# A four-layer gated cross-attention model: sorted experts with a longer lead, spread zeroing, two chunks' gathered rows on GpSimd, and another bank for the attention's output

## Chip, cores and metric

The kernel runs on one core of a Trainium2 chip, in one launch. The metric is device time in microseconds (us), from start to end of the execution; lower is better. It is written by hand, engine by engine, with semaphores; no scheduler decides the order.

## The reference

x has 16 batches of 128 tokens of width 128, the context as many. Four layers, each a cross-attention (16 heads of 8) and a feed-forward part of another kind, both behind a layer norm and a gate:

```python
for L in range(4):
    x = x + tanh(g_xattn[L]) * xattn[L](layernorm(x), ctx)
    x = x + tanh(g_ffn[L]) * ffn[L](layernorm(x))

def xattn(q_in, kv):                      # L3 masks keys, all have 16 heads of 8
    q, k, v = heads(q_in @ Wq), heads(kv @ Wk), heads(kv @ Wv)
    return join(softmax(q @ k.T / sqrt(8)) @ v) @ Wo

def ffn0(x):                              # 8 experts, the best 2 of each token
    s = sigmoid(x @ gate_w)
    top, idx = top_k(s, 2)
    w = scatter(idx, top / (sum(top) + 1e-6))
    eo = gelu(x @ up_w[e]) @ down_w[e]    # every e, gelu with erf, 128 -> 512 -> 128
    out = (gelu(x @ sw_up) @ sw_down) * 0.1 + sum_e w[e] * eo[e] * 0.1
    return out / (max(abs(out), over a token) + 1e-6)
...
```

Layer 1's feed-forward is a two-matrix MLP with dequantised weights and silu on its own layer norm, with the residual added; layer 2's is a gated MLP whose intermediate values are rounded to 16 bits by a maximum over the whole tensor; layer 3's is one product of int8 values.

## The kernel before

X stays in SBUF. A **chunk** is four batches; NC = 4. Products are made of float16 high and low halves: `product3` (L812) issues three matmuls (L814, L815, L816), and `low` (L160, recorded as L162) makes a low half.

**Attention** (PE L900, ACT L1434, DVE L1923). One loop over steps n on every engine. The unit is a quarter of a batch b (four heads), 64 in a layer. PE makes the scores of unit n into bank n%2 (L873), DVE takes the row maxima (L1915), and PE starts scores only when the maxima of unit n−2 are there. Five steps behind a batch's start (NT_LAG) PE transposes its maxima into bank 7 (L1015 in layers 2 and 3, L1017 in layers 0 and 1); ACT copies them as high half (NMZ L1452, NHL L1457), DVE makes the low half (NMR or NHL, L162, six steps behind, L_LAG); eight steps behind come the shifted scores (L944, L946), exp on ACT (L1488), the values (L958) into bank 4+b%2, ACT's copy OC (L1495), four transposes into bank 6 (L1007), reciprocal and product ON on DVE (L2009, L2015), the transpose of ON (L1024, bank 7, second quarter), ACT's copy OT (L1464), the output product (L978, bank 7, third quarter) and 21 steps behind (X_LAG) DVE's update of X (L1945). Three tenants share bank 7; semaphores keep them apart (x_done, nm_lo):

```python
if b >= 4 + wait // 4:                       # the transpose of maxima
    pe.wait_ge(x_done, batches0 + b - 3 - wait // 4)
...
pe.wait_ge(nm_lo, batches0 + min(b + 4 + wait // 4, NB))   # the transpose of ON
if b >= 1:
    pe.wait_ge(x_done, batches0 + b)
```

Queries and keys travel through DRAM: SP writes a chunk's projections (put_queries, L477, L479) and stacks a batch's queries by four DMAs (L449) into one of five slots SQ. The first stacks of batches 1 and 3 of a layer are issued on POOL (`first_stacks`, L588), the others on SP.

**Experts of layer 0.** While layer 0's attention runs, POOL makes the low halves of the expert weights, 18 times two instructions (L680, L681), and had before that issued two DMAs that zero xsort (L655). POOL scatters every token's row twice into xsort by its place (32 DMAs, L687). Then 46 blocks of 128 rows (two halves of 23), each of one expert; groups of up to four blocks are loaded (SP, L510) and stored to ysort (SP, L518). For a block PE transposes (L1159, a group at a time, 3 blocks ahead), reads the expert's number from a table (value_load, L1169), makes the up products (12 matmuls into bank j%3, `sorted_up`, L1166) one block ahead of the down products (12, `sorted_down`, L1179); ACT makes four gelus (L1554), DVE the two halves (`sorted_split`, L2169: L2175 and L162), ACT copies a group's output (L1564). The up product of block m waits until block m−3 has its gelu. POOL then gathers, 8 DMAs for each chunk (L698): chunks 0 and 1 from the first half of ysort while the loop runs, chunk 2 and 3 when all is stored. DVE weights and adds the rows (`gathered`, L1893, eight operations at L1900), normalises by the largest value and updates X (`expert_update`, L1880), makes the statistics (L1904), the inverse root (L1793) and the normalised rows (`normed`, L1870) for the next attention: for chunk 0 and 1 behind the loop, one after the other with PE's transposes (L848), ACT's high half (L1412), DVE's low half (L1850), the queries and their halves (L1393, L1728); for chunk 2 and 3 inside attention(1), at units 9 and 20. POOL adds layer 1's output bias to X before its first update (residual_bias L660, add_bias L668).

## Time and profile before

| | |
|---|---|
| median of 3 runs | 891.47 us (890.07 to 891.88) |
| profiled execution | 890.19 us, span of its instructions 888.5 us |
| mean granted TensorE clock | 0.899 |
| busy: PE, DVE, ACT, POOL | 635.8, 627.2, 452.3, 306.2 us |
| moved by DMA | 59.40 MB in 105688 packets |

The rows further below are from the profiled execution. A timeline row gives start and length in us, engine, line, operation, output<-inputs and, in brackets, how long the engine sat idle before and what ended that. SPq is SP's queue issuing DMAs, PEld TensorE's weight load. A windows row gives the stretch and its length in us, then for PE, PEld, DVE, ACT and POOL the busy us and, in brackets, the instructions, then the granted clock as a share, the DMA engines' busy share and GB/s. A waits row gives who waited for whom, the us in total, the times and the longest in us. The DMA table gives what was moved, how often, KB each and us to landing. In the diff, the parts named `values` and transposes are PE's, `hi_part` and `query_sums` ACT's, the low half's step and the last piece DVE's.

### The profile page before, as it was taken

To read this page: it belongs to the slowest core of one execution; us is meant where nothing else is said; L and a number is where in the kernel's file an instruction comes from. 1 tells how busy PE (TensorE), PEld (TensorE's weight loads), DVE (VectorE), ACT (ScalarE), POOL (GpSimd) and SP (SyncE) were. 2 spreads that over 40 slices of the span, in tenths; PEclk is the share of its full clock that TensorE was granted. 3 is DMA by queue.
4 is the path that set the end of the run, shared out by engine and by line. 5 is a ranking of instruction groups with operands and counts; after the bars stand their busy time and mean duration, and the time that the engine had idled before them with its cause. 6 is when DMAs were issued, how large, how long until landed. Compare 5 with 4: busy or idle time off the path is not lost. (4 is left out here: it accounts for less than half of the span.)

```text
span 888.5 us, 21716 instructions
## 1 busy us (share of the span) xinstructions
PE 635.8 (72%) x7951; PEld 485.7 (55%) x7951; DVE 627.2 (71%) x1646; ACT 452.3 (51%) x895; POOL 306.2 (34%) x390
## 2 busy tenths in 40 slices
PE   0586899638888878436697987799996705588882
PEld 0364677326666655225576765588883204356661
DVE  5895876684454444569888656876758998778977
ACT  2353687534555555213464654266564743156671
POOL 4650085067100330360166745232320200243333
PEclk9997999769899999759898999999999956779995
DMA  6499330113111220131432011133301000213201
GB/s 233 138 286 235 101 87 3 24 34 99 37 28 43 64 75 25 39 94 33 129 95 81 14 24 40 34 81 87 75 11 24 1 0 1 71 48 72 52 9 49
DMA packets 105688, 59.40 MB, mean 67 GB/s; under 512 B 74249, under 2 KB 100786, under 8 KB 105202
## 3 DMA queue, kind: packets, MB, share of 16 engines
q1 hardware_dynamic: 96034, 44.25, 17.8%
q0 software_dynamic: 9552, 13.76, 5.7%
q8 instruction: 68, 1.11, 0.5%
q14 instruction: 34, 0.28, 0.1%
HBM read 38.92 MB, written 24.78 MB: 72 GB/s over the span
## 5 line engine op out<-in xcount | busy, mean ns | idle before, releaser
L1488 ACT ACTIVATE PR<-bank 128x512 f32<-128x512 f32 x256 | 151.6, 594 | 133.5 <-PE bank L946 78.3
L1915 DVE TENSOR_REDUCE NM<-bank 128x4 f32<-128x512 f32 x256 | 172.5, 677 | 32.2 <-PE bank L873 30.6
L873 PE MATMUL bank<-SK,SQ 128*128 128x128 f16 x1024 | 115.4, 229 | 34.5 <-DVE NM L1915 18.7
L944 PE MATMUL bank<-SQ,SK 128*128 128x128 f16 x1024 | 134.0, 222 | 0.2 <-ACT PR L1488 0.2
L814 PE MATMUL bank<-REGION 128*128 128x128 f16 (+1 forms) x432 | 98.2, 234 | 44.6 <-DVE REGION L162 21.3
L873 PEld LDWEIGHTS bank<-SK,SQ 128*128 128x128 f16 x1024 | 83.4, 104 | 58.3 <-DVE NM L1915 21.5
L775 POOL DMA_DIRECT2D SQ<-NMR x128 | 69.8, 548 | 128.4 <-DVE NMR L162 118.3
L1554 ACT ACTIVATE REGION<-bank,BT 128x128 f32<-128x128 f32 x184 | 69.3, 456 | 54.2 <-PE bank L816 54.2
L815 PE MATMUL bank<-REGION 128*128 128x128 f16 (+1 forms) x432 | 96.8, 231 | 0.0
L816 PE MATMUL bank<-REGION 128*128 128x128 f16 (+1 forms) x432 | 96.6, 231 | 0.0
L944 PEld LDWEIGHTS bank<-SQ,SK 128*128 128x128 f16 x1024 | 94.2, 100 | 1.7 <-issue 1.0
L958 PE MATMUL bank<-PR,VAF 128*32 128x128 f32 x2048 | 84.7, 283 | 0.8 <-ACT PR L1488 0.8
L814 PEld LDWEIGHTS bank<-REGION 128*128 128x128 f16 (+1 forms) x432 | 43.2, 100 | 66.3 <-issue 38.9
L2175 DVE TENSOR_SCALAR REGION<-REGION,BT 128x512 f16<-128x512 f32 x46 | 22.6, 492 | 73.9 <-ACT REGION L1554 69.9
L946 PE MATMUL bank<-NHL,SELW 128*128 128x128 f16 x512 | 73.1, 224 | 0.0
L958 PEld LDWEIGHTS bank<-PR,VAF 128*32 128x32 f32 x2048 | 48.3, 110 | 16.9 <-ACT PR L1488 1.8
L946 PEld LDWEIGHTS bank<-NHL,SELW 128*128 128x128 f16 x512 | 51.4, 100 | 0.1
L687 POOL DMA_INDIRECT xsort<-REGION,IDX x32 | 34.9, 1089 | 41.2 <-DVE IDX L2101 31.7
L820 PE MATMUL bank<-WAH 128*128 128x512 f16 x68 | 19.3, 443 | 41.4 <-DVE SCAL L2252 37.6
L815 PEld LDWEIGHTS bank<-REGION 128*128 128x128 f16 (+1 forms) x432 | 43.9, 102 | 5.9 <-issue 0.2
L816 PEld LDWEIGHTS bank<-REGION 128*128 128x128 f16 (+1 forms) x432 | 44.0, 102 | 2.6 <-issue 0.3
L1007 PE MATMUL bank<-ID,OC 128*128 128x128 f32 x256 | 39.5, 277 | 4.9 <-DVE XT L1850 2.6
(363 smaller groups left out, 1526.8 us busy)
## 6 DMA issues: line engine op xcount, KB each, us to landing
SK<-kscr SPq DMA_DIRECT2D x64, 128.0 KB, 2.6
SQ<-qscr SPq DMA_DIRECT2D x224, 32.0 KB, 2.3
kscr<-PJH SPq DMA_DIRECT2D x32, 128.0 KB, 2.4
qscr<-PJH SPq DMA_DIRECT2D x32, 128.0 KB, 2.1
xsort<-q_const_in POOLq DMA_DIRECT2D x2, 1472.0 KB, 14.9
REGION<-xsort SPq DMA_DIRECT2D x10, 256.0 KB, 3.7
ysort<-REGION SPq DMA_DIRECT2D x10, 256.0 KB, 2.4
REGION<-up_w_in SPq DMA_DIRECT2D x3, 768.0 KB, 6.7
```

What stands on the lines that cost most here:

```text
L775: pool.dma_start(SQ[32 * j + 7:32 * j + 12:4, b % SLOTS, j, :], NMR[8 * j:8 * (j + 1), b % 4, :]).then_inc(max_in[j][b % 2], 16)
L814: pe.matmul(dst, wh, xh, start=start, stop=False)
L815: pe.matmul(dst, wh, xl, start=False, stop=False)
L816: return pe.matmul(dst, wl, xh, start=False, stop=stop)
L873: mm = pe.matmul(dst[:, cols], SQ[:, slot, j, cols], SK[:, slot, cols], start=L != 2, stop=True)
L944: mm = pe.matmul(dst[:, cols], SK[:, slot, cols], SQ[:, slot, j, cols], start=L != 2, stop=L in NEAR)
L946: mm = pe.matmul(dst[:, cols], SELW[:, NG * j + g, :], NHL[:, b % 2, :], start=False, stop=True)
L958: mm = pe.matmul(bank[4 + b % 2][32 * g:32 * (g + 1), P * j:P * (j + 1)], VAF[:, at:at + 32], PR[:, j, P * g:P * (g + 1)], start=True, sto ...
L1007: mm = pe.transpose(bank[6][:, P * j:P * (j + 1)], OC[:, b % 2, P * j:P * (j + 1)], ID[:])
L1488: act.activation(PR[:, m % 4, :], bank[2 + m % 2][:], ACT.Exp, scale=float(DK) ** -0.5).then_inc(exp_done, 1)
L1554: ins = act.activation(GS[:, j % RING, w], bank[j % RING][:, w], ACT.Gelu, bias=BT[:, j, i:i + 1], scale=BT[:, j, NI:NI + 1])
L1915: ins = dve.tensor_reduce(to, bank[n % 2][:].rearrange("p (g t) -> p g t", g=NG), AX.X, ALU.max, negate=True)
```

## The change

1. Experts: up products are made two blocks ahead (UP_LEAD), the transposes of a group four (LEAD). The vector work on chunks 0 and 1 (sum, update, statistics, root, normalised rows) stands behind the splits of blocks 35 to 38 and 39, 41, 43, 44; chunk 0's transposes, queries and halves in blocks 39 to 42. Behind the loop remain chunk 1's.
2. The zeroing of xsort becomes 16 DMAs of 184 KB, one behind each of the first 16 low halves on POOL.
3. Chunks 2 and 3: POOL multiplies the gathered rows by their weights and adds them (`summed`), the third before it gathers the fourth; DVE waits for that (x_pre) at the same units.
4. Layer 1's first stacks of batches 1 and 3 move from POOL to SP (FIRSTS). `stacked` and its counts follow.
5. Attention, every layer: the transpose of ON and the output product go into bank 4+(b+1)%2, and the waits follow: the transpose of maxima waits for the low half of the batch before, the transpose of ON for ACT's copy OC of batch b+1 (oc_cp b+2, a count), the first values of a batch for the update of X three batches back. DVE makes the low half a step later.

```diff
-LEAD = 3
+LEAD = 4
+UP_LEAD = 2
+FIRSTS = (0, 2, 3)
...
+def firsts(L):
+    return sum(layer <= L for layer in FIRSTS)
 def stacked(L, b):
...
-    return 80 * (L * per_layer + b // SLOTS + 1) - 64 * (L + 1) * (slot in FIRST)
+    return 80 * (L * per_layer + b // SLOTS + 1) - 64 * firsts(L) * (slot in FIRST)
...
                     store_group(q)
+                    if q == len(GROUPS) - 2:
+                        put_queries(1, 0)
...
                 if L == 1:
                     sorted_rows()
-                put_queries(L, 0)
+                else:
+                    put_queries(L, 0)
...
-                for b in (0, 2):
+                for b in (0, 2) if L in FIRSTS else range(BC):
                     stack_queries(sp, L, b, stack_in[b % SLOTS])
...
-            for rows in xsort:
-                zeros = a["q_const"][1:2, :].to_broadcast((BLOCKS * P * P * 2 // (NG * CT), NG * CT))
-                pool.dma_start(rows.rearrange("r d -> (r d)").bitcast(F16).rearrange("(o t) -> o t", t=NG * CT), zeros
-                               ).then_inc(scr_rest, 16)
...
                     pool.tensor_tensor(lo[:, e, :], raw[:, e, :], hi[:, e, :], ALU.subtract).then_inc(moe_lo, 1)
+                    if 2 * e + i < 2 * 8:
+                        h, part = divmod(2 * e + i, 8)
+                        n = BLOCKS * P // 8
+                        rows = xsort[h][n * part:n * (part + 1)].rearrange("r d -> (r d)").bitcast(F16)
+                        zeros = a["q_const"][1:2, :].to_broadcast((n * P * 2 // (NG * CT), NG * CT))
+                        pool.dma_start(rows.rearrange("(o t) -> o t", t=NG * CT), zeros).then_inc(scr_rest, 16)
...
-            pool.wait_ge(scr_rest, 64)
+            pool.wait_ge(scr_rest, 32 + 16 * 16)
...
+            def summed(c):
+                pool.wait_ge(y_in[c], 16 * EXPERTS_OF * BC)
+                pool.wait_ge(route, 5)
+                pool.wait_ge(bias_add, c + 1)
+                for k in range(EXPERTS_OF):
+                    for i in range(BC):
+                        row, b = gathered_rows(c, k)[:, P * i:P * (i + 1)], BC * c + i
+                        ins = pool.tensor_scalar(row, row, WK[:, k, b:b + 1], 1.0, ALU.mult, ALU.mult)
+                order(ins)
+                order(pool.tensor_tensor(expert_sum(c), expert_sum(c), gathered_rows(c, 0), ALU.add))
+                pool.tensor_tensor(expert_sum(c), expert_sum(c), gathered_rows(c, 1), ALU.add).then_inc(x_pre, 1)
             gather(2)
-            first_stacks(1)
+            summed(2)
             gather(3)
+            summed(3)
...
+                    if j == 0 and b >= 3:
+                        pe.wait_ge(x_done, batches0 + b - 2)
...
-                        pe.matmul(bank[7][:, 2 * P:3 * P], OT[:, b % 2, :], WO[:, L, :], start=True, stop=True
+                        pe.matmul(bank[4 + (b + 1) % 2][:, 0:P], OT[:, b % 2, :], WO[:, L, :], start=True, stop=True
...
-                        if b >= 4 + wait // 4:
-                            pe.wait_ge(x_done, batches0 + b - 3 - wait // 4)
+                        if b >= 1:
+                            pe.wait_ge(nm_lo, batches0 + b)
...
-                        pe.wait_ge(nm_lo, batches0 + min(b + 4 + wait // 4, NB))
-                        if b >= 1:
-                            pe.wait_ge(x_done, batches0 + b)
-                        pe.transpose(bank[7][:, P:2 * P], ON[:, b % 2, :], ID[:]).then_inc(ot_done, 1)
+                        pe.wait_ge(oc_cp, batches0 + min(b + 2, NB))
+                        pe.transpose(bank[4 + (b + 1) % 2][:, P:2 * P], ON[:, b % 2, :], ID[:]).then_inc(ot_done, 1)
...
-                e = {0: sorted_up(0)}
+                e = {j: sorted_up(j) for j in range(UP_LEAD)}
...
-                    if j + 1 < 2 * BLOCKS:
-                        e[j + 1] = sorted_up(j + 1)
+                    if j + UP_LEAD < 2 * BLOCKS:
+                        e[j + UP_LEAD] = sorted_up(j + UP_LEAD)
                     sorted_down(j, e.pop(j))
...
+                    if j == 39:
+                        transposes(1, 0, bank[6])
+                    if j == 41:
+                        pe.wait_ge(bias_add, NC)
+                        queries(1, 0, bank[7])
+                transposes(1, 1, bank[6])
+                pe.wait_ge(p_sum, query_job(1, 0) + 1)
+                queries(1, 1, bank[7])
...
+                    if j == 40:
+                        hi_part(2, 0, bank[6])
+                    if j == 42:
+                        query_sums(1, 0, bank[7])
...
-                    b = due(n, L_LAG)
+                    b = due(n, L_LAG + 1)
...
                         if n == at:
-                            gathered(c)
+                            dve.wait_ge(x_pre, c - 1)
...
+                    for c, at in ((0, (35, 36, 37, 38)), (1, (39, 41, 43, 44))):
+                        if j == at[0]:
+                            gathered(c)
+                        if j == at[1]:
+                            expert_update(c)
+                        if j == at[2]:
+                            chunk_stats(c)
+                        if j == at[3]:
+                            inverse_root(MV, slice(BC * c, BC * (c + 1)))
+                            for b in range(BC * c, BC * (c + 1)):
+                                normed(1, b)
```

DVE at the end of the expert blocks. Before (L2175 and L162 are a block's split, L1900 is `gathered`, L1884 to L1889 `expert_update`, L1776 the statistics):

```order
L2175 TENSOR_SCALAR REGION<-REGION,BT 128x512
L162 SCALAR_TENSOR_TENSOR REGION<-REGION,BT 128x512
L1900 SCALAR_TENSOR_TENSOR PR<-XT,WK,PR 128x128 x8
L1884 TENSOR_REDUCE SMALL<-PR 128x4
L1885 TENSOR_SCALAR SMALL<-SMALL 128x4
...
L1889 SCALAR_TENSOR_TENSOR X<-PR,SMALL,X 128x128 x4
L1776 BN_STATS ST<-X 128x6 x4
```

After the change (the same functions have the lines L2205 and L163, L1930, L1914 to L1919; L2196 is the low half of a group's input):

```order
L2205 TENSOR_SCALAR REGION<-REGION,BT 128x512
L163 SCALAR_TENSOR_TENSOR REGION<-REGION,BT 128x512
L2196 TENSOR_TENSOR REGION<-bank,REGION 128x512
L1930 SCALAR_TENSOR_TENSOR PR<-XT,WK,PR 128x128 x8
L2205 TENSOR_SCALAR REGION<-REGION,BT 128x512
L163 SCALAR_TENSOR_TENSOR REGION<-REGION,BT 128x512
L1914 TENSOR_REDUCE SMALL<-PR 128x4
...
L1919 SCALAR_TENSOR_TENSOR X<-PR,SMALL,X 128x128 x4
```

The sum of chunk 0 and its update now stand between the splits of blocks 35, 36 and 37.

POOL between the scatter and layer 1's bias. Before:

```order
L687 DMA xsort<-REGION,IDX 2944x128 x32
L698 DMA XT<-ysort,IDX 128x128 x8
L698 DMA REGION<-ysort,IDX 128x128 x16
L449 DMA SQ<-qscr 32x4x128 x8
L698 DMA REGION<-ysort,IDX 128x128 x8
L660 TENSOR_SCALAR GBO<-ROWS,TG 128x128
L668 TENSOR_TENSOR X<-X,GBO 128x512 x2
```

After:

```order
L710 DMA REGION<-ysort,IDX 128x128 x16
L728 TENSOR_SCALAR REGION<-REGION,WK 128x128 x8
L730 TENSOR_TENSOR REGION<-REGION 128x512
L731 TENSOR_TENSOR REGION<-REGION 128x512
L710 DMA REGION<-ysort,IDX 128x128 x8
...
L666 TENSOR_SCALAR GBO<-ROWS,TG 128x128
L674 TENSOR_TENSOR X<-X,GBO 128x512 x2
```

The third chunk's sum stands ahead of the fourth's gather, and the fourth's ahead of the bias; the stacks are gone from here.

## Rows read from the trace of the kernel before

**Rows 1.** Windows view: stages of the span, each engine's busy time in it.
```profile
84.00:150.00 66.00, 59.98 (x973) 49.46 (x971) 50.39 (x130) 51.23 (x105) 33.98 (x37) 0.99 0.27 74
221.00:363.80 142.80, 116.41 (x1170) 86.90 (x1170) 66.53 (x112) 82.62 (x210) 19.63 (x20) 0.96 0.16 45
363.80:394.00 30.20, 6.54 (x28) 3.02 (x29) 19.09 (x78) 4.55 (x7) 17.34 (x22) 0.51 0.24 64
394.00:440.00 46.00, 31.16 (x460) 24.78 (x459) 41.83 (x122) 17.52 (x34) 8.82 (x11) 0.91 0.31 90
440.00:520.00 80.00, 69.73 (x1041) 56.70 (x1038) 57.91 (x144) 47.05 (x98) 45.75 (x33) 0.94 0.24 61
559.00:676.00 117.00, 105.44 (x1739) 89.89 (x1736) 82.88 (x227) 62.71 (x128) 34.91 (x64) 1.00 0.23 56
783.00:867.00 84.00, 70.48 (x1121) 54.77 (x1119) 69.79 (x226) 57.07 (x119) 32.65 (x59) 0.97 0.21 48
```

**Rows 2.** Waits view, DVE, whole span.
```profile
DVE NM L1915 <- PE bank L873: 30.6, 43, 6.4
DVE NMR L162 <- ACT NMZ L1452: 23.1, 26, 2.1
DVE NHL L162 <- ACT NHL L1457: 22.5, 26, 2.0
```

**Rows 3.** Timelines of POOL, PE, DVE (idle before in brackets), and the DMA table.
```profile
59.89 1.27 POOL L655 DMA_DIRECT2D xsort<-q_const_in  x2
...
80.17 0.61 PE L873 MATMUL bank<-SK,SQ 128*128 128x128 f16 x4 [6.08 <-DMA SQ<-qscr]
...
80.82 0.69 DVE L1915 TENSOR_REDUCE NM<-bank 128x4 f32<-128x512 f32 x1 [6.43 <-PE bank L873]
...
xsort<-q_const_in POOLq DMA_DIRECT2D x2, 1472.0 KB, 14.9
```

**Rows 4.** Waits of PE from 221 to 363.8, and timeline of the last blocks.
```profile
PE bank L814 <- DVE REGION L162: 2.9, 6, 0.9
...
359.71 0.10 PEld L814 LDWEIGHTS bank<-REGION 128*128 x1 [0.76 <-issue]
...
363.89 0.23 PE L814 MATMUL bank<-REGION 128*128 x1 [1.79 <-DVE REGION L162]
```

**Rows 5.** Timelines of DVE and PE behind the experts.
```profile
363.67 2.31 DVE L1900 SCALAR_TENSOR_TENSOR PR<-XT,WK,PR 128x128 f32<-128x128 f32 x8
...
371.69 1.11 DVE L1874 TENSOR_SCALAR REGION<-X,MV,RSTD 128x128 f32<-128x128 f32 x4
...
388.28 1.12 PE L848 MATMUL bank<-ID,REGION 128*128 128x128 f32 x4 [11.38 <-DVE REGION L1874]
...
393.87 1.03 PE L873 MATMUL bank<-SK,SQ 128*128 128x128 f16 x8 [1.54 <-ACT PJ L1393]
```

**Rows 6.** Timelines of POOL and DVE around layer 1's start; landing of gathered rows.
```profile
368.52 0.94 POOL L698 DMA_INDIRECT REGION<-ysort,IDX  x1 [46.08 <-DMA ysort<-REGION]
...
377.27 0.95 POOL L698 DMA_INDIRECT REGION<-ysort,IDX  x1 [0.30 <-issue]
...
397.03 0.39 POOL L660 TENSOR_SCALAR GBO<-ROWS,TG 128x128 f32<-128x128 f32 x1
397.51 2.49 POOL L668 TENSOR_TENSOR X<-X,GBO 128x512 f32<-128x512 f32 x2
...
DMA to landing us min/median/max: 2.2/2.5/4.3
...
403.85 2.30 DVE L1900 SCALAR_TENSOR_TENSOR REGION<-REGION,WK 128x128 f32<-128x128 f32 x8
...
424.75 1.78 DVE L1900 SCALAR_TENSOR_TENSOR REGION<-REGION,WK 128x128 f32<-128x128 f32 x6
```

**Rows 7.** Timelines of POOL and DVE, first scatter of rows.
```profile
183.25 2.67 POOL L687 DMA_INDIRECT xsort<-REGION,IDX  x1 [0.30 <-issue]
...
182.96 2.11 DVE L2116 TENSOR_TENSOR PR<-PR,EXPERTS 128x1104 f32<-128x1104 f32 x1
```

More of the change, by code:

```diff
@@ L864, in scores @@
                     pe.wait_ge(stack_in[slot], stacked(L, b))
-                    if b in FIRST:
-                        pe.wait_ge(first_in[b // 2], 64 * (L + 1))
+                    if b in FIRST and L in FIRSTS:
+                        pe.wait_ge(first_in[b // 2], 64 * firsts(L))
                 if n >= 2:
@@ L1216, in experts @@
                         routed_bias(BIAS_AT.index(j - 2))
-                for c in range(2):
-                    transposes(1, c, bank[6])
-                    if c == 0:
+                    if j == 39:
+                        transposes(1, 0, bank[6])
+                    if j == 41:
                         pe.wait_ge(bias_add, NC)
-                    else:
-                        pe.wait_ge(p_sum, query_job(1, 0) + 1)
-                    queries(1, c, bank[7])
+                        queries(1, 0, bank[7])
+                transposes(1, 1, bank[6])
+                pe.wait_ge(p_sum, query_job(1, 0) + 1)
+                queries(1, 1, bank[7])
             def quantised_transposes(c, to):
@@ L1463, in attention @@
                             act.wait_ge(y_done, batches0 + b - 1)
-                        act.copy(OT[:, b % 2, :], bank[7][:, P:2 * P]).then_inc(ot_cp, 1)
+                        act.copy(OT[:, b % 2, :], bank[4 + (b + 1) % 2][:, P:2 * P]).then_inc(ot_cp, 1)
                     c = chunk_at(T_STEPS[L], n - 1)
@@ L1583, in experts @@
                         sorted_out(q - 1)
+                    if j == 40:
+                        hi_part(2, 0, bank[6])
+                    if j == 42:
+                        query_sums(1, 0, bank[7])
                 sorted_out(len(GROUPS) - 1)
-                for c in range(2):
-                    hi_part(2, c, bank[6])
-                    query_sums(1, c, bank[7])
+                hi_part(2, 1, bank[6])
+                query_sums(1, 1, bank[7])
             def norm_sums(c, of):
@@ L1944, in attention @@
                             dve.wait_ge(xb_done, NC * L + b // BC + 1)
-                        dve.scalar_tensor_tensor(out=X[:, b, :], in0=bank[7][:, 2 * P:3 * P], scalar=TG[:, L:L + 1],
+                        dve.scalar_tensor_tensor(out=X[:, b, :], in0=bank[4 + (b + 1) % 2][:, 0:P], scalar=TG[:, L:L + 1],
                                                  in1=X[:, b, :], op0=ALU.mult, op1=ALU.add).then_inc(x_done, 1)
```

17 lines of the change are left out of this document (7 added, 10 removed).

## The prediction, made before the changed kernel ran

> **What bounds the kernel now.** I read the span cut into stages first, since the busy shares of the whole say little: TensorE is busy 72% of it, VectorE 71%, and which of them sets the pace changes. In [rows 1] the reader is to compare each stage's length with the busier of PE and DVE. In layer 0's attention (84 to 150) PE is busy 60.0 of 66.0 us, in the sorted experts (221 to 363.8) 116.4 of 142.8, and in the hole behind them (363.8 to 394) nothing is full: PE 6.5 of 30.2, DVE 19.1, clock 0.51. Layer 1's attention is DVE's at first (41.8 of 46.0) and PE's later (69.7 of 80.0), layer 2's is PE's (105.4 of 117.0), layer 3's is shared by both (70.5 and 69.8 of 84.0). Then the waits of the vector queue [rows 2]: besides scores (30.6 us) it waits 22.5 and 23.1 us for ScalarE's copy of the transposed maxima, each time for about 0.9 us. Then, at the places of the edits, the timelines [rows 3 to 6].
>
> **Zeroing in sixteen pieces.** The two transfers of 1472 KB are issued at 59.89 and land after some 15 us; the stacks of queries that are issued behind them come late, and PE stands 6.08 us for them at 80.17, DVE 6.43 us [rows 3]. Nothing fills that gap, and it is on the path: all of it should go. I take 7.5 us for it, since the pipeline limps behind the gap; the bounds are 9.6 (half as much again as DVE's wait) and 3 (the stacks are late for another reason in part). The pieces go between the low halves of the expert weights on POOL. Sixteen issues at 0.64 us (1.27 for two, [rows 3]) are 10 us on POOL, which is busy 34.0 of the 66.0 us in which it does that work [rows 1], so they fit beside TensorE's attention, and the first rows are scattered only at 183 [rows 7]. If the cover were gone they would cost up to 3 us. **−7.5.**
>
> **Attention: output and transpose in the other bank, low half a step later.** No instruction is added or removed. TensorE's transpose of maxima no longer waits for an update of X, and DVE asks for ScalarE's copy one unit later, so the 45.6 us of [rows 2] in NHL and NMR waits should nearly vanish. What that gives is bounded by the idle time of the busier engine: 6.0 us in layer 0, 4.2 + 10.3 in layer 1, 11.6 in layer 2, 13.5 in layer 3 [rows 1], together 45.6 too (by chance). An engine that waits less here will wait more for the other's next result (scores for the maxima, maxima for the scores), because neither is often idle. I take a third: 3, 5, 2 and 5. **−15**, bounds 0 and −45.
>
> **Experts: up products two ahead, layer 1's first chunks in the loop.** TensorE's waits for the split halves are small: 2.9 us in six, and 1.79 us before the last block [rows 4]. They go, 4.7 in the sum below. The rest of the gap in a block is its own weight load behind a register (0.76 us, [rows 4]), which stays. So the loop's period of 3.1 us (142.8 for 46 blocks) hardly shrinks.
> What counts is the hole. Before, DVE starts at 363.67 with the sum of chunk 0's rows, ends the normalised rows at 371.69 + 1.11, and does the same again for chunk 1; PE's transposes start at 388.28 and the first score at 393.87 [rows 5]. After the change both chunks' vector work lies inside blocks 35 to 44, chunk 0's transposes and queries too; behind the loop only chunk 1's transposes, halves and queries stand: 393.87 − 388.28 = 5.6 us. In the loop the moved work isn't free. It is twice 9.1 us and 1.4 us of halves, 19.6 us on DVE, which is busy 66.5 of 142.8 us, so has 1.66 us to spare in a block, 16.6 in ten. It lacks 3 us, and ScalarE and TensorE detour for transposes and queries in blocks 39 to 42. I add 1.7 us for PE's own instructions (1.12 and about 0.6) and 5 us of stalls. The last block, whose down product starts at 363.89 [rows 4] and is over 1.3 us later, at 365.2, then ends at 365.2 − 4.7 + 6.7 = 367.2, and the first score follows 0.5 + 5.6 us on: 373.3 in place of 393.87. **−20.6**; bounds −25 (no stall) and −14 (twice the stall and a chain of chunk 1 slowed by the low clock).
>
> **Third and fourth chunk on GpSimd.** The gather of chunk 2 starts at 368.52, 3.3 us behind the experts' end of 365.2: about 370.5 after the change. Its eight issues take 9.7 us (368.52 to 377.27 + 0.95), the landing 2.5 [rows 6]. Then eight multiplications and two additions: a 128x128 multiplication by a scalar took 0.39 us on POOL, a 128x512 addition 1.25 [rows 6]: 8 x 0.39 + 2 x 1.28 and handovers, 6.0. The sum is ready at 370.5 + 9.7 + 2.5 + 6.0, about 388.8. DVE asks for it at unit 9, which it reached 10.0 us behind the first score (403.85 and 393.87, [rows 5, 6]): 383.3. It stalls 5.5 us there, with the row maxima of unit 9 behind it, for which PE waits at unit 11. In return DVE has 2.3 us less to do for each chunk (eight at 0.29, [rows 5]). Chunk 3's sum follows 18.4 us behind, at 407.2. DVE had reached unit 20 some 30 us behind the first score (424.75 is in the middle of its eight operations, [rows 6]); 373.3 + 30 + 5.5 − 2.3 is 406.5, so little wait is left there; the bias that POOL adds behind it (0.39 + 2.49, [rows 6]) holds X some 1.5 us. **+2.9**, bounds 0 and +8.
> The one slow row on POOL beside a two-input vector operation [rows 7]: a scatter issue of 2.67 us started 0.3 us after DVE's 128x1104 product of 2.11 us began and lasted until it was over; the gather's issues take 0.95 [rows 6]. The Trainium skill ("SBUF — State Buffer", section "SBUF: two separate sides") says that VectorE and GpSimdE share a pair of ports as an exclusive lock, and the loser fully blocks; the trace agrees in this one row. By that rule the ten POOL operations of a chunk would be held up between DVE's two-input operations, and the term above would be nearer its upper end; that is the third rival. The other way, "Trainium Architecture — The Big Picture" (section "The five engines, in one table") has GpSimdE 2x slower than VectorE on streaming elementwise work; by it the sum of a chunk would be an estimated 4.6 us, not 6.0, and the stall 1.4 us shorter; for one multiplication the trace shows 0.39 against 0.29 [rows 5, 6].
> The first stacks of layer 1 leave POOL for SP, which has nothing else there.
>
> **Sum.** −7.5 − 15 − 20.6 + 2.9 = −40.2 us against the profiled execution of 890.19: 850.0. The median of the runs is 891.47, 1.3 above it: 851.3.
>
> **Rivals.**
> 1. The attention edit gives nothing: the waits for ScalarE's copies turn into waits for scores at the same places. For: in layer 2 PE is nearly full, and DVE's waits cost nothing. Against: layers 1 and 3 have 14.5 and 13.5 us in which neither is full. 851.3 + 15 = 866. Chance 0.22.
> 2. The attention edit gives nearly all of the idle there, about 30: PE, not held by X, runs ahead. 851.3 − 15 = 836. Chance 0.15.
> 3. POOL's sums are held by DVE's operations, ten operations a chunk, each held for half of a DVE instruction of some 1 us (L1874's four rows take 1.11, a maximum 0.69, [rows 3, 5]), so 5 us later at unit 9: 856. For: [rows 7]. Against: most of DVE's instructions in that stage have one input in SBUF or none. Chance 0.15.
> 4. It ends slower: the up products two ahead need the third bank, whose gelu has to be over by the time. TensorE's up(j+2) waits for gelu(j−1) instead of up(j+1) for gelu(j−2), so one down product less lies between. If ScalarE's four gelus (with copies between them) end over 4.4 us behind their up product, each block takes 1.2 us more: 46 x 1.2 = 55 against 40 gained, 906. Against: ScalarE is busy 82.6 of 142.8 us [rows 1], 1.8 us a block, and waits for TensorE. Chance 0.03.
> 5. The zeroing pieces only move the contention: the late stacks appear in the first half of layer 0's attention again, and 6 us come back: 857. Chance 0.10. (That it does not do what it says is only possible here: the stack may be late for the queue it lies in, not for the zeroes.)
>
> **Numbers.** My forecast has 0.35; with rivals 3 and 5 beside it the mass lies from 845 to 858. Ends: rivals 2 and 1 with a few us of the other terms, so 836 to 868, with about 0.1 outside on either side. A measurement of this kernel can tell 0.2% (1.8 us) from no change. Only rival 4 ends above that: faster 0.96, same 0.01, slower 0.03.
>
> **What would show it.** Right: no wait of PE on SQ near 80 and layer 0's stages some 7 us earlier; hardly any DVE wait on NHL and NMR; the last block's down product without a wait on the split; the first score of layer 1 some 6 us behind the end of the experts, where it is 29 now; a wait of DVE for POOL of about 5 us at unit 9 of layer 1, and little at unit 20. Wrong: waits of DVE on scores that grow by what NHL and NMR lose (rival 1); PE waits on L1554's successor in every block (rival 4); sums on POOL of over 8 us a chunk (rival 3); SQ waits elsewhere in layer 0 (rival 5); blocks 35 to 44 longer than 3.8 us each on average.

## The result, and the profile after

The changed kernel takes 862.3 us (median of 4 runs, 861.09 to 863.53) against 890.94 us: ratio 0.9678, interval 0.9659 to 0.9698, so 3.2% faster. Its profiled execution took 863.53 us, the span is 861.8 us, the mean granted clock 0.906. Forecast were 851.3 us, with a range of 836 to 868.

Where the time went is best read from marks that both traces have: the starts of DVE's row maxima (the first and last of layer 0, the first of each layer), the first and the last gelu of the sorted blocks, and the end. Lengths in us between two marks, each taken from the timelines of the profiled executions:

| stage | before | after | difference |
|---|---|---|---|
| layer 0's maxima, first to last | 107.2 | 99.6 | −7.6 |
| to the blocks' first gelu | 75.7 | 80.1 | +4.5 |
| to their last gelu | 141.0 | 139.1 | −1.9 |
| to layer 1's first maxima | 32.5 | 12.7 | −19.9 |
| to layer 2's first | 164.3 | 165.2 | +0.9 |
| to layer 3's first | 212.6 | 210.1 | −2.5 |
| to the end | 117.0 | 116.8 | −0.3 |

The windows view of the changed kernel over its own stages; columns as in [rows 1]:

```profile
84.00:138.00 54.00, 50.18 (x808) 41.69 (x807) 42.84 (x111) 42.22 (x89) 33.22 (x42) 0.97 0.41 114
218.00:357.00 139.00, 115.80 (x1165) 86.22 (x1165) 79.87 (x171) 81.02 (x212) 20.04 (x21) 0.96 0.16 44
357.00:369.70 12.70, 5.92 (x38) 4.01 (x39) 6.08 (x20) 3.06 (x6) 2.06 (x3) 0.53 0.30 88
369.70:416.00 46.30, 33.44 (x455) 26.36 (x453) 37.09 (x104) 16.89 (x34) 30.45 (x42) 0.83 0.38 108
416.00:496.00 80.00, 68.31 (x1039) 55.25 (x1037) 59.16 (x145) 45.82 (x98) 45.67 (x33) 0.96 0.24 63
535.00:652.00 117.00, 107.00 (x1748) 90.73 (x1745) 85.17 (x237) 63.67 (x129) 34.78 (x64) 1.00 0.23 56
757.00:841.00 84.00, 71.77 (x1119) 54.91 (x1116) 69.56 (x226) 54.96 (x119) 33.99 (x62) 0.96 0.21 48
```

The hole behind the blocks (third row) is as empty as before, PE 5.9 us of 12.7 at a clock of 0.53, but 17.5 us shorter. In the blocks DVE is busy 79.9 us where it was 66.5. Layer 1's 46 first us still have PE at 33 of 46. Layers 2 and 3 hardly differ from [rows 1].

The waits of DVE and of PE:

```profile
DVE NM L1945 <- PE bank L899: 49.2, 84, 1.7
DVE VAF L1766 <- POOL REGION L731: 4.3, 1, 4.3
DVE NHL L163 <- ACT NHL L1484: 3.0, 2, 1.5
DVE NMR L163 <- ACT NMZ L1479: 1.6, 1, 1.6
...
PE bank L970 <- DVE NHL L163: 17.4, 12, 4.1
PE bank L986 <- DVE X L1975: 11.1, 7, 5.1
PE bank L899 <- DVE NM L1945: 9.2, 16, 2.0
PE bank L899 <- DMA SQ<-qscr: 8.9, 7, 4.9
```

Against [rows 2], the waits for NHL and NMR have gone from 45.6 us to 4.6, as the edit meant; the waits for scores have gone from 30.6 us in 43 places to 49.2 in 84, though the one of 6.4 us near 80 is no longer among them. PE has got waits of 17.4 us for DVE's NHL that it did not have. For X it waited 27.2 us in three places of the attention (in the transposes of maxima and of ON) and waits 11.1 us in one now, at the values. So most of the waiting is moved, not removed.

Behind the blocks, in DVE's, PE's and POOL's timelines (compare [rows 5, 6]):

```profile
361.32 0.75 DVE L163 SCALAR_TENSOR_TENSOR REGION<-REGION,BT 128x512 f16<-128x512 f32 x1
...
362.22 0.28 PE L840 MATMUL bank<-REGION 128*128 x1 [2.52 <-DVE REGION L163]
363.49 1.06 PE L874 MATMUL bank<-ID,REGION 128*128 128x128 f32 x4
369.02 1.03 PE L899 MATMUL bank<-SK,SQ 128*128 128x128 f16 x8 [1.54 <-ACT PJ L1420]
...
367.03 0.95 POOL L710 DMA_INDIRECT REGION<-ysort,IDX  x1 [50.77 <-DMA ysort<-REGION]
...
378.67 2.81 POOL L728 TENSOR_SCALAR REGION<-REGION,WK 128x128 f32<-128x128 f32 x8 [1.87 <-DMA REGION<-ysort,IDX]
...
382.89 1.26 POOL L731 TENSOR_TENSOR REGION<-REGION 128x512 f32<-128x512 f32 x1
...
384.19 0.75 DVE L1766 SCALAR_TENSOR_TENSOR VAF<-bank,DK_,ROWS 128x512 f32<-128x512 f32 x1 [4.32 <-POOL REGION L731]
```

After the last split (361.32) only chunk 1's transposes and queries stand before the first score at 369.02: 5.5 us from 363.49, as [rows 5] gave. The last block's down product still waits for its split, and longer than before: 2.52 us at 362.22, where [rows 4] have 1.79. POOL has chunk 2's sum in 5.5 us (378.67 to 384.15), and DVE waited 4.32 us for it at unit 9.

The 4.5 us that layer 0's end gave back were in no part of the forecast. POOL (first five rows) and DVE (last six) at that place:

```profile
142.77 1.16 POOL L687 TENSOR_TENSOR REGION<-REGION 128x512 f16<-128x512 f32 x1
...
144.50 0.71 POOL L686 TENSOR_SCALAR REGION<-REGION,SC 128x512 f32<-128x512 f32 x1
145.29 1.16 POOL L687 TENSOR_TENSOR REGION<-REGION 128x512 f16<-128x512 f32 x1
...
147.20 1.16 POOL L687 TENSOR_TENSOR REGION<-REGION 128x512 f16<-128x512 f32 x1
...
142.93 1.04 DVE L1827 TENSOR_SCALAR SMALL<-MV 128x12 f32<-128x12 f32 x1
...
144.24 0.49 DVE L1815 TENSOR_TENSOR SMALL<-RSTD 128x12 f32<-128x12 f32 x1
144.76 0.47 DVE L1816 SCALAR_TENSOR_TENSOR SMALL<-SMALL 128x12 f32<-128x12 f32 x1
145.26 0.17 DVE L1817 SCALAR_TENSOR_TENSOR SMALL<-SMALL 128x12 f32<-128x12 f32 x1
145.47 1.01 DVE L1818 SCALAR_TENSOR_TENSOR RSTD<-SMALL,RSTD 128x12 f32<-128x12 f32 x1
146.51 0.63 DVE L1819 TENSOR_TENSOR SMALL<-RSTD 128x12 f32<-128x12 f32 x1
```

These are DVE's inverse roots of the first twelve batches, 12 numbers in each partition. The nine take 0.11 (the first) and 0.17 us each when nothing holds them, as the first experiment shows. Here five of them take 1.04, 0.49, 0.47, 1.01 and 0.63, a sixth 1.01, and all of these but the 0.49 end 0.02 to 0.04 us behind a POOL instruction: 142.93 + 1.04 = 143.97 against 142.77 + 1.16 = 143.93; 144.76 + 0.47 = 145.23 against 145.21; 145.47 + 1.01 = 146.48 against 146.45. The root of 0.49 began while POOL issued a zeroing DMA (143.88 to 144.46) and ended 0.27 us behind that. The one of 0.17 at 145.26 began 0.03 us ahead of a POOL instruction. The nine roots take from 142.93 to 148.39, 5.5 us where the kernel before needed 1.8. In the kernel before, POOL's pass over the expert weights ended at 150.0, just ahead of the roots at 151.15. Now layer 0 is 7.6 us earlier, and 16 issues of 0.6 us lie between the low halves, so the pass still runs until 148.4.

### The profile page after: what moved, and what is told of

Same layout as the page of the kernel before. It is cut to its first block and busy times, and to the rows that moved or that the text cites. A ratio compares the mean times of both kernels' runs of the same rounds, so it can differ in the third digit from the quotient of the medians.

```text
span 861.8 us, 21744 instructions
## 1 busy us (share of the span) xinstructions
PE 635.6 (74%) x7951; PEld 485.8 (56%) x7951; DVE 628.5 (73%) x1630; ACT 445.2 (52%) x895; POOL 320.9 (37%) x416
## 3 DMA queue, kind: packets, MB, share of 16 engines
q8 instruction: 68, 1.11, 0.5%
## 5 line engine op out<-in xcount | busy, mean ns | idle before, releaser
L1945 DVE TENSOR_REDUCE NM<-bank 128x4 f32<-128x512 f32 x256 | 173.7, 681 | 52.0 <-PE bank L899 49.2
L970 PE MATMUL bank<-SQ,SK 128*128 128x128 f16 x1024 | 134.8, 223 | 18.1 <-DVE NHL L163 17.4
L986 PE MATMUL bank<-PR,VAF 128*32 128x128 f32 x2048 | 85.7, 286 | 12.1 <-DVE X L1975 11.1
L2205 DVE TENSOR_SCALAR REGION<-REGION,BT 128x512 f16<-128x512 f32 x46 | 22.5, 489 | 34.8 <-ACT REGION L1581 34.2
L710 POOL DMA_INDIRECT REGION<-ysort,IDX x24 | 23.1, 964 | 57.6 <-DMA ysort<-REGION 50.8
```

Of the source, the lines that this page charges most:

```text
L970: mm = pe.matmul(dst[:, cols], SK[:, slot, cols], SQ[:, slot, j, cols], start=L != 2, stop=L in NEAR)
L986: mm = pe.matmul(bank[4 + b % 2][32 * g:32 * (g + 1), P * j:P * (j + 1)], VAF[:, at:at + 32], PR[:, j, P * g:P * (g + 1)], start=True, sto ...
L1945: ins = dve.tensor_reduce(to, bank[n % 2][:].rearrange("p (g t) -> p g t", g=NG), AX.X, ALU.max, negate=True)
```

## The experiments

Each was timed beside the kernel before on one chip, and edits the changed kernel unless it says otherwise. The ratios are to the kernel before; their intervals are some 2 us to either side, so two of these kernels that differ by less than about 3 us can't be told apart by the total. Stage lengths are from one profiled execution each; layer 0's first stage alone scatters from 98.1 (at a granted clock of 1.00) to 101.5 us (at 0.97) over kernels that have it nearly in common, so a stage's difference below some 3 us there says nothing.

**1. The zeroing behind the low halves.**

```diff
-                    if 2 * e + i < 2 * 8:
-                        h, part = divmod(2 * e + i, 8)
...
+            for h in range(2):
+                for part in range(8):
...
```

> The 16 zeroing DMAs are issued behind the last low half of the expert weights instead of between them. Theory: in the changed kernel they make POOL's pass of low halves end at 148.4 instead of some 10 us earlier, and DVE's inverse roots of the first 12 batches (142.9 to 148.4) are held up by POOL's instructions: 1.04, 0.49, 0.47, 1.01, 0.63, 1.01 us where they took 0.17 before. Then POOL's pass ends at about 139, the nine root instructions take 1.8 us together instead of 5.5, the expert blocks start 3.5 to 4.5 us earlier and the time is about 858. Rival: the 4.5 us that are lost between layer 0's last maxima and the first gelu of the blocks come from the waits of the last batches (or from a lower clock), and the time stays at 862 within 1.

856.64 us, ratio 0.9618 (0.9592 to 0.9645), 5.7 us less than the changed kernel and the intervals apart. POOL and DVE at the place:

```profile
140.10 1.16 POOL L687 TENSOR_TENSOR REGION<-REGION 128x512 f16<-128x512 f32 x1
141.21 8.24 POOL L693 DMA_DIRECT2D xsort<-q_const_in  x16
...
141.44 0.11 DVE L1827 TENSOR_SCALAR SMALL<-MV 128x12 f32<-128x12 f32 x1
141.58 0.17 DVE L1814 TENSOR_SCALAR RSTD<-SMALL 128x12 int32<-128x12 int32 x1
...
147.20 0.26 DVE L2039 RECIPROCAL REC<-bank 128x16 f32<-128x16 f32 x1 [0.97 <-PE bank L1035]
```

The pass ended at 141.26, the first root starts at 141.44, and the roots take 0.11 and 0.17 us each. Last maxima to first gelu: 74.4 us instead of 80.1. The theory holds, and the gain was even above it. The two traces show where the rest comes from: the roots are over 3.7 us earlier, counted from the last maxima; at the next batch's reciprocal it is 5.0, since DVE waits 0.97 us there for PE's transposes (147.20) where the changed kernel has

```profile
153.71 0.26 DVE L2039 RECIPROCAL REC<-bank 128x16 f32<-128x16 f32 x1 [2.26 <-PE bank L1035]
```

and 0.5 us more comes at the low halves of the experts' input.

**2. The low half at its old step.**

```diff
-                    b = due(n, L_LAG + 1)
+                    b = due(n, L_LAG)
```

> DVE makes the low half of the maxima at the step where it did before the change (six steps behind); the new banks stay. Theory: the later step is what makes PE wait 17.4 us for DVE's NHL in layers 0 and 1 (12 times, up to 4.1), so those waits go, DVE's waits for ScalarE's copies come back to about half of their 45 us, and the time falls by 2 to 4 us, all of it in layers 0 and 1. Rival: both orders cost the same, since DVE's step only moves the wait between NHL and the maxima: within 1 us of 862. Second rival (the forecast's own reasoning): the later step is what helps, so 3 to 5 us slower, mostly in layers 2 and 3.

860.93 us, ratio 0.9655 (0.9632 to 0.9678): 1.4 less than the changed kernel, within the intervals. Its waits:

```profile
DVE NM L1945 <- PE bank L899: 25.1, 45, 1.7
PE bank L899 <- DVE NM L1945: 22.4, 27, 4.2
DVE NMR L163 <- ACT NMZ L1479: 22.0, 23, 2.1
DVE NHL L163 <- ACT NHL L1484: 21.6, 23, 2.0
```

PE's waits for NHL are gone, but it waits 22.4 us for maxima (9.2 in the changed kernel), and DVE's waits for ScalarE are back at 43.6 us in exchange for 24 us fewer on scores. Waits were traded for others, and the stages stay: layer 1's is 165.3 us both ways, layer 0's differs by 0.9, inside its scatter, layer 2's is 209.4 for 210.1. The rival of 3 to 5 us slower is out. A gain of 2 us can't be excluded by this total alone, but the seventh experiment shows none either.

**3. The attention part undone.**

```diff
-                        pe.matmul(bank[4 + (b + 1) % 2][:, 0:P], OT[:, b % 2, :], WO[:, L, :], start=True, stop=True
+                        pe.matmul(bank[7][:, 2 * P:3 * P], OT[:, b % 2, :], WO[:, L, :], start=True, stop=True
...
-                            pe.wait_ge(nm_lo, batches0 + b)
+                            pe.wait_ge(x_done, batches0 + b - 3 - wait // 4)
...
-                    b = due(n, L_LAG + 1)
+                    b = due(n, L_LAG)
```

> The whole attention part of the change undone: bank 7 for the transpose of ON and the output product, the old waits, the low half at its old step; all else as changed. Theory (first rival of the prediction): the edit gains next to nothing, the time is 862 to 866, layer 2's 64 maxima take 94.9 us instead of 93.7 and layer 3's 81.1 instead of 80.6. The forecast's own value would be 877.

866.39 us, ratio 0.9712 (0.9689 to 0.9736): the whole edit is worth 4.1 us, give or take 3, and not 15. It sits in one layer: layer 2's stage is 213.7 us here (212.6 before the change), 210.1 with the new banks. About one of these 3.6 us is the clock: the 64 maxima of that layer ran at a granted 0.98 here, at 1.00 before and after the change, and took 96.2, 94.9 and 93.7 us. Against the kernel before, at the same clock, the layer gains 2.5 us. Layer 1's stage is 164.4 against 165.2, layer 3's 117.3 against 116.8.

**4. Up products one block ahead.**

```diff
-LEAD = 4
-UP_LEAD = 2
+LEAD = 3
+UP_LEAD = 1
```

> Up products one block ahead and group transposes three ahead, as before the change; the work on chunks 0 and 1 stays in the loop. Theory: the second block of lead covers DVE's longer pieces (2.3 us of gathered rows between two splits), so without it PE waits for the split in blocks 36 to 45, and the loop is 6 to 12 us longer: 868 to 874. Rival: the lead is worth only the waits that the kernel before showed (4.7 us): 867. Second rival: ScalarE's order limits the loop either way: 862 within 1.

866.07 us, ratio 0.9711 (0.9688 to 0.9735): 3.8 us slower, near the rival's 867. The loop is 5.0 us longer (144.1 instead of 139.1), but the hole is 2.2 us shorter (10.5 for 12.7). PE's wait for splits in the loop is 6.2 us in 11 places against 3.7 in 6, its wait for gelus 11.7 us in 18 against 6.0 in 10. So the second block of lead is worth less than the theory had it, and more of its effect is on the wait for gelus than on the one for splits.

**5. Chunks 2 and 3 on VectorE.**

```diff
-                            dve.wait_ge(x_pre, c - 1)
+                            gathered(c)
...
-            summed(2)
```

> Chunks 2 and 3 are weighted and added by DVE at units 9 and 20 as before the change; all else as changed (POOL gathers both chunks one after the other). Theory: the sum on GpSimd costs DVE a wait of 4.3 us at unit 9 and saves 2 x 2.3 us of its work, so it is worth nothing or costs up to 3: layer 1's unit 20 comes 27 to 30 us behind its unit 0 instead of 31.8, and the time is 859 to 862. Rival: without it DVE waits for the gathered rows at unit 9 nearly as long (the gather ends at 376.8, its landing 2.5 later, DVE asks at 379.9), so the rows are there, and DVE's extra 4.6 us make the run 2 to 4 us slower.

864.14 us, ratio 0.969 (0.9673 to 0.9706), which can't be told from the changed kernel. Unit 20 comes 30.0 us behind unit 0 instead of 31.8, and by unit 40 it is level (69.0 and 68.8). Where the sums are made doesn't matter in this place; both theories named half of it.

**6. Chunks 0 and 1 behind the blocks again.**

```diff
-                    for c, at in ((0, (35, 36, 37, 38)), (1, (39, 41, 43, 44))):
-                        if j == at[0]:
-                            gathered(c)
...
+                for c in range(2):
+                    gathered(c)
+                    expert_update(c)
```

> The vector work, transposes and queries of chunks 0 and 1 stand behind the expert blocks again, as before the change; the up products stay two ahead, and all else stays as changed. Theory: the hole between the last gelu of the blocks and layer 1's first maxima is 32 us again instead of 12.7; the loop, freed of the pieces, ends 3 to 6 us earlier; the time is 876 to 880. Rival: the loop is no shorter, and the time is 882.

876.05 us, ratio 0.9824 (0.9809 to 0.984): 13.8 us slower, the low end of what the theory gave. Three stages say why. The hole is 35.2 us for 12.7, the loop 135.0 for 139.1, as expected. But layer 1's stage is 159.7 us for 165.2: the gathers and sums of chunks 2 and 3 run in the longer hole, and DVE waits for none of them. So the moved work wins 18.4 us at the first score and gives 5.5 of them back in layer 1. The loop without the pieces (135.0) also prices the longer lead by itself: 6.0 us less than the 141.0 of the kernel before, and 5.1 less than the 140.1 that the old lead takes in the eighth experiment at the same granted clock (0.99; the kernel before has 0.96). In it PE waits 1.0 us in 3 places for splits, where the kernel before has 4.7 in 7 with the last block's, and 10.7 us in 17 for gelus, where it has 16.4 in 26.

**7. Zeroing behind, and the low half at its old step.**

```diff
-                    b = due(n, L_LAG + 1)
+                    b = due(n, L_LAG)
```

(with the edit of the first experiment)

> Two edits on the changed kernel: the zeroing behind the low halves, and DVE's low half of the maxima at its old step. Theory: they touch different waits and add up: 862.3 less 5.7 less 1.4 gives 855. Rival: the low half's step gives nothing beyond noise: 857.

859.07 us (854.48 to 859.77), ratio 0.9619 (0.9596 to 0.9642), the same as the first experiment's 0.9618. The step adds nothing to it, as the rival had it.

**8. The kernel before with the spread zeroing alone.**

```diff
-            for rows in xsort:
...
+                    if 2 * e + i < 2 * 8:
...
-            pool.wait_ge(scr_rest, 64)
+            pool.wait_ge(scr_rest, 32 + 16 * 16)
```

> The kernel before with the spread zeroing alone (16 pieces between the low halves). Theory: layer 0's last maxima come 6 to 7 us earlier (no wait of PE for SQ near 80), but DVE's inverse roots then run beside POOL's pass and lose 3 to 4 us, and the time is 887 to 889, not the 884 that the forecast's term gives. Rival: the SQ stacks are late for another reason and the wait at 80 stays: 891.

884.25 us, ratio 0.9919 (0.9905 to 0.9934): 7.3 us less than the kernel before on that chip (891.54), as the forecast's term and against the theory's total. The stages show both effects: layer 0's maxima take 99.7 us for 107.2, and last maxima to first gelu 79.0 for 75.7, with three of the nine roots at 1.12, 0.62 and 1.02 us. So 3.4 us were returned here too. All stages together are 5.2 us shorter in the profiled executions (884.96 against 890.19); that the medians have 7.3 is not explained by any stage, since these two executions lie 0.7 above and 1.4 below their medians. That the total agrees with the forecast's term is thus in part luck.

**9. Chunk 2 on VectorE, chunk 3 on GpSimd** (on top of the first experiment).

```diff
-                        if n == at:
-                            dve.wait_ge(x_pre, c - 1)
+                        if n == at and c == 2:
+                            gathered(c)
+                        if n == at and c == 3:
+                            dve.wait_ge(x_pre, 1)
...
             gather(2)
-            summed(2)
             gather(3)
             summed(3)
```

> On top of the zeroing behind the low halves (856.6): chunk 2 is weighted and added by DVE at unit 9 as before the change, chunk 3 by GpSimd. Theory: DVE's 4.3 us wait at unit 9 becomes 2.3 us of its own work, and POOL, free 5.5 us earlier, has chunk 3's sum long before unit 20: unit 20 comes 29 to 30 us behind unit 0 instead of 32, and 853 to 855 in all. Rival: layer 1 takes back what is gained by unit 20 until its last unit, as it did with both sums on DVE, and the time stays at 856 to 857.

859.35 us, ratio 0.9641 (0.9618 to 0.9665): no gain. Unit 20 came 35.2 us behind unit 0, not 29 to 30. DVE and POOL there:

```profile
381.93 0.30 DVE L1813 TENSOR_SCALAR RSTD<-SMALL 128x4 int32<-128x4 int32 x1
...
384.18 1.12 DVE L1820 SCALAR_TENSOR_TENSOR RSTD<-SMALL,RSTD 128x4 f32<-128x4 f32 x1
...
387.23 1.18 DVE L1903 TENSOR_SCALAR REGION<-X,MV,RSTD 128x128 f32<-128x128 f32 x1
...
381.14 2.80 POOL L728 TENSOR_SCALAR REGION<-REGION,WK 128x128 f32<-128x128 f32 x8 [2.23 <-DMA REGION<-ysort,IDX]
384.02 1.26 POOL L730 TENSOR_TENSOR REGION<-REGION 128x512 f32<-128x512 f32 x1
```

DVE no longer waits at unit 9, but its roots for chunk 2 now run while POOL weights chunk 3. Seven of them take 0.30 or 0.31 us beside POOL's 128x128 multiplications or 1.12 beside its 128x512 addition, where they take 0.16. The two rows normalised next take 0.76 and 1.18 us beside further additions of POOL, where such a row takes 0.34. Against the fifth experiment, which has no sums on POOL, unit 20 is 5.2 us later: 1.6 in the roots, 1.3 in the two rows, and the rest mostly in waits of DVE for scores (0.55 and 1.65 us, where it had none and 0.37).

**10. The sums asked for later** (on top of the first experiment).

```diff
-                        if n == at:
-                            dve.wait_ge(x_pre, c - 1)
-                        if n == at + 1:
+                        if n == at + 3:
+                            dve.wait_ge(x_pre, c - 1)
                             expert_update(c)
...
-                        if n == at + 2:
+                        if n == at + 4:
                             chunk_stats(c)
-                        if n == at + 3:
                             inverse_root(MV, slice(BC * c, BC * (c + 1)))
```

> On top of the zeroing behind the low halves (856.6): both sums on GpSimd, but DVE asks for them at units 12 and 23 instead of 9 and 20, and makes update, statistics and root in two units instead of four. Theory: the sum is ready by unit 12, so the 4.3 us wait goes; unit 20 comes 28 us behind unit 0, and 853 to 855 in all. Rival: the gain is taken back in the second half of layer 1, where PE is busy 68 of 80 us: 856 to 857.

856.15 us (852.62 to 862.47), ratio 0.9613 (0.9586 to 0.964). The wait is 0.5 us instead of 4.5, and unit 20 comes 29.8 us behind unit 0 instead of 32.1. But behind it DVE waits 2.99 us for the bias that POOL adds to X (0.82 in the first experiment), unit 25 comes at the same 45.6 us in both, and at layer 2's first maxima layer 1 has taken 164.7 us instead of 165.3. The total alone can't tell the theory from the rival; the traces show the rival's course: what is saved at unit 9 is waited for later.

**11. Small POOL operations beside the roots** (on top of the first experiment).

```diff
+            for _ in range(20):
+                order(pool.tensor_scalar(GBO[:], GBO[:], 1.0, 1.0, ALU.mult, ALU.mult))
             for h in range(2):
```

> The zeroing behind the low halves, but with 20 multiplications by 1.0 of a 128x128 f32 tile of POOL's own (0.38 us each) between the last low half and the first zeroing DMA; the output is unchanged and nothing waits for them but the zeroing, which has 30 us to spare. Theory (DVE's instructions on SBUF operands are held while a POOL instruction on SBUF runs): the nine root instructions of DVE that run at 141.4 to 143.2 are stretched from 0.17 to 0.3 to 0.5 us each, 1.8 us together to 3 to 4, and DVE's normalised rows behind them too; the first gelu of the blocks comes 1.5 to 4 us later than in the run without them (210.8), the total 858 to 861. Rival (the 5.6 us lay in the queue of the zeroing DMAs, not in the engines): the roots stay at 0.17 each and the time at 857.

857.81 us, ratio 0.9633 (0.9609 to 0.9658), as without them. The roots stayed at 0.17 us; the normalised rows behind them did not stay at 1.11 us for four:

```profile
143.74 7.75 POOL L689 TENSOR_SCALAR GBO<-GBO 128x128 f32<-128x128 f32 x20
...
144.10 0.17 DVE L1816 TENSOR_SCALAR RSTD<-SMALL 128x12 int32<-128x12 int32 x1
144.31 0.17 DVE L1817 TENSOR_TENSOR SMALL<-RSTD 128x12 f32<-128x12 f32 x1
...
145.96 1.33 DVE L1890 TENSOR_SCALAR REGION<-X,MV,RSTD 128x128 f32<-128x128 f32 x4
...
146.47 0.43 DVE L1890 TENSOR_SCALAR REGION<-X,MV,RSTD 128x128 f32<-128x128 f32 x1
146.53 0.30 POOL L689 TENSOR_SCALAR GBO<-GBO 128x128 f32<-128x128 f32 x1
```

The forecast of 3 to 4 us in the roots was wrong. But the run does not show that small POOL operations leave DVE alone. Each of the 20 waits for the one before it, so there are gaps of some 0.08 us between them, and the eight roots of 0.17 us fell in step with them: four begin within 0.02 us of a multiplication's start (144.10 and 144.12, for one), the other four begin 0.12 to 0.13 us before the end of one and end 0.04 to 0.05 us behind it (144.31 + 0.17 = 144.48 against 144.43). So none began in the middle of one. The rows came at other points, and two of the first four took 0.43 and 0.47 us instead of 0.34, each until 0.07 us behind a multiplication's end (146.90 against 146.83). Four rows cost 0.2 us more in this way, too little to see in the total.

**12. Wide POOL operations beside the roots** (on top of the first experiment).

```diff
+            order(pool.memset(SCR[:], 0.0))
+            for _ in range(6):
+                order(pool.tensor_tensor(SCR[:], SCR[:], SCR[:], ALU.add))
             for h in range(2):
```

> As the run with 20 small multiplications beside DVE's roots (which did not stretch them: 0.17 each beside POOL's 128x128 operations of 0.39), but with one memset and six additions of a 128x512 f32 tile of POOL's own, some 1.26 us each, in their place; the output is unchanged. Theory (a POOL operation of two SBUF inputs or a long one holds DVE's operations on SBUF until it ends, a short one doesn't): the nine roots take 1.8 us plus about a POOL operation for each two or three of them, 5 us in all, as in the changed kernel, and the first gelu of the blocks comes 78 to 80 us behind layer 0's last maxima instead of 74.5. Rival (the low halves hold DVE for what they are, with their scale read from SBUF or their f16 output): the roots stay at 0.17 each and the distance at 74.5.

864.97 us, ratio 0.9711 (0.9688 to 0.9734): 8.3 us slower than the first experiment, for seven instructions whose result nothing uses and for which nothing waits.

```profile
143.30 6.69 POOL L691 TENSOR_TENSOR SCR<-SCR 128x512 f32<-128x512 f32 x6
...
143.49 0.89 DVE L1819 TENSOR_TENSOR SMALL<-RSTD 128x12 f32<-128x12 f32 x1
144.41 0.17 DVE L1820 SCALAR_TENSOR_TENSOR SMALL<-SMALL 128x12 f32<-128x12 f32 x1
144.62 0.90 DVE L1821 SCALAR_TENSOR_TENSOR SMALL<-SMALL 128x12 f32<-128x12 f32 x1
```

Every root that begins inside one of the additions ends with it (143.49 + 0.89 = 144.38, and 143.30 + 1.05 = 144.35); those that begin just ahead of one are free (144.41, where the next addition starts at 144.43). Two of the normalised rows behind them are held as well, for 0.93 and 1.20 us. Last maxima to first gelu took 81.0 us, as in the changed kernel, where the low halves did it.

## Why the prediction was right, and by how much it was off

The direction and the range were right; the forecast was 11 us too low. The attention's term was 10.9 us too large, and layer 0's end gave back 4.5 us that no term had; against that the experts gave 1.2 more, and the sums on GpSimd cost nothing that could be measured, where 2.9 were forecast. By its own terms:

- **Zeroing, −7.5.** Right for the gap near 80: layer 0's maxima are 7.6 us shorter in the changed kernel, 7.5 with this edit alone. Not right as a net term: with what comes back at layer 0's end the two stages are 3.1 us shorter together in the changed kernel, 4.1 with the edit alone. The sentence that failed is that the sixteen issues fit beside TensorE's attention. They fit beside PE, but the pass of POOL that they lengthen ran into DVE's roots, and that cost 3.7 us in the roots and 5.7 in all (first experiment; the twelfth brings the loss back with other instructions). The bound "up to 3" had the right place and the wrong victim.
- **Attention, −15.** The step that failed. The whole edit is worth 4.1 us. The third of the idle time that was taken was a guess between ends; the first rival ("the waits turn into waits for scores") describes what happened, but for layer 2, where 2.5 us were gained at the same clock. There PE was the fuller engine, and it is idle 10.0 of 117 us now instead of 11.6. It was not the waits on NMR: in the second experiment they are back in that layer, 14.3 us in 14 places as before, and the 64 maxima still take 93.7 us instead of 94.9. What the traces show gone is on PE: some 1.1 us before the transposes of ON (the profile names no releaser), and, behind the last maxima, waits for X of 1.6 and 1.9 us that are one of 2.3 now. In the other layers PE and DVE hand units to each other, and taking a wait from the one gives one to the other (second experiment).
- **Experts and hole, −20.6.** The size is right: −1.9 and −19.9 make −21.8. Two readings within it are not. The waits for split halves, which were to go, are 7.5 us in 8 places instead of 4.7 in 7, since the moved pieces delay the splits; the last block's down product waits 2.52 us. And the longer lead was worth 5.1 to 6.0 us (forecast 4.7) by itself, which fits only by luck: much of it comes from PE's waits for gelus, which the working leaves out (16.4 us before, 10.7 in the sixth experiment, 6.0 in the changed kernel), while waits for which the profile names no releaser grew (4.4, 10.2 and 13.0 us). The moved pieces lengthened the loop by 4.1 us (forecast 6.7). The first score comes 5.5 us behind the last transposes, as read from [rows 5].
- **Sums on GpSimd, +2.9.** The wait at unit 9 was 4.3 us (forecast 5.5) and the sum 5.5 us (6.0). (The 18.4 us between the two sums are 18.2 by their own terms; nothing hangs on it.) The stage came out at +0.9, and it hides one thing: the head start of the experts' edit is worth 5.5 us less than it looks, since chunks 2 and 3 aren't there yet (sixth experiment). Neither engine for the sums nor a later ask gets them back (experiments 5, 9 and 10).
- **Rivals.** 1 was nearly the case (866 forecast for it, 862.3 measured). 2 is out. 3, that POOL's sums would be held by DVE, is out: POOL's operations took 2.81 us for eight, and 1.26 each. Its mechanism exists, in the changed kernel the other way round. Nor was the scatter issue in [rows 7] alone: the kernel before has a second one, 1.91 us from 187.49, beside the next such product of DVE, and both end 0.8 us behind the product. 4 is out: the loop is shorter, and PE waits less for gelus. 5 is out for the stretch near 80; PE's waits for SQ fell from 13.0 to 8.9 us.

Where the rest of the 5.7 us comes from is read from two traces (DVE's longer wait for PE's transposes), and not tried. Layer 2's gain is shown to belong to the banks and their waits and not to the low half's step, but no experiment takes the new waits apart one by one.

## What to carry to other kernels

When two engines hand units to each other, a wait on a third engine that comes and goes with them is worth what the fuller engine loses by it, stage by stage; a share of a total over the span is no estimate. When an edit makes a stage earlier, look for what then runs beside its end on the other engines: an off-path pass that used to be over just in time can hold up the path. Moving work out of a hole wins the hole less what else was hidden in it, here 5.5 of 18.4 us.

## What the runs showed of the hardware

VectorE's instructions with operands in SBUF can be held until a GpSimd instruction ends. A root of 0.17 us took 0.89 when it began inside one of POOL's 128x512 additions, and 1.01 inside one of its 128x512 low halves (145.47 in the changed kernel); a root of 0.16 took 0.30 beside 128x128 multiplications that followed each other without a gap (ninth experiment). The start decides here: a root that began 0.02 us ahead of an addition was not held. The longest case in the changed kernel is outside the edits, and the kernel before has one like it (3.17 us): a low half of the queries, 0.69 us in the median of 32, in layer 1:

```profile
443.54 3.14 POOL L759 TENSOR_SCALAR REGION<-REGION 128x1152 f32<-128x1152 f32 x1
...
443.79 3.20 DVE L1758 TENSOR_TENSOR PJL<-PJ,PJH 128x512 f16<-128x512 f32 x1 [0.48 <-ACT PJ L1420]
```

It began 0.25 us behind POOL's 3.14 us instruction and ended 0.3 us behind it. Row maxima, which read PSUM, took 681 ns on average against 677 before, and none of the 256 took over 694, although 46 of them began inside a POOL operation on SBUF. The Trainium skill ("SBUF — State Buffer", section "SBUF: two separate sides") has an exclusive lock on a pair of ports that VectorE and GpSimdE share, held for the whole instruction, and lists two kinds of VectorE operations that take it: those with two SBUF inputs, against a GpSimd operation that reads SBUF, and those in a 2-port performance mode. By that rule the roots with two inputs are held and the maxima are not, and the traces agree. Held were also instructions with one tensor from SBUF: the first root (1.04 us at 142.93 for 0.11, and 0.31 in the twelfth experiment beside a memset, which reads nothing), an integer root (1.12 us in the eighth) and the normalised rows. Whether these ran in such a mode no trace here shows.

The fastest version is the changed kernel with the zeroing behind the low halves: 856.64 us, ratio 0.9618, and as fast within the interval with the later ask (856.15).
